# Cross attention: queries of two token tiles projected together, as three fp32r terms of 256 columns

**Trace summary.** The page is one execution under the profiler, slowest core; times in us unless marked ns, Lnnn a source line. Parts: engine busy times, 40 slices in busy tenths (PEclk is TensorE's granted clock), DMA queues, the critical chain, the costliest instruction groups (busy, mean ns, idle before and its releaser), DMA issues. The chain is left out here.

```text
span 1202.1 us, 31291 instructions
## 1 busy us (share of the span) xinstructions
PE 1152.7 (96%) x10592; PEld 968.5 (81%) x10592; DVE 890.6 (74%) x1996; ACT 587.0 (49%) x1785; POOL 623.5 (52%) x764
## 2 busy tenths in 40 slices
PE   7999999999999999999998799999999999789998
PEld 6868878888787887888876688878878888689998
DVE  5466878778787787877875897778777788556774
ACT  3444444444444444444454566666766667612221
POOL 0277656566565665656664665545554546312221
PEclk9999999999999999999998999999999999899999
DMA  9512111121111111121121300000000000000000
GB/s 346 190 54 72 54 55 52 54 70 53 54 53 58 66 53 54 53 63 60 53 68 39 140 2 1 1 2 2 1 2 1 2 1 1 1 2 18 17 17 19
DMA packets 26535, 57.23 MB, mean 48 GB/s; under 512 B 3136, under 2 KB 7616, under 8 KB 24768
## 3 DMA queue, kind: packets, MB, share of 16 engines
q1 hardware_dynamic: 26432, 55.96, 14.3%
HBM read 53.86 MB, written 2.10 MB: 47 GB/s over the span
## 5 line engine op out<-in xcount | busy, mean ns | idle before, releaser
L806 PE MATMUL ps<-rounded 128*128 128x256 f32 (+1 forms) x992 | 292.9, 295 | 6.3 <-issue 2.9
L807 PE MATMUL ps<-rounded 128*128 128x256 f32 (+1 forms) x992 | 283.1, 285 | 0.0
L808 PE MATMUL ps<-rounded 128*128 128x256 f32 (+1 forms) x992 | 283.0, 285 | 0.0
L513 POOL TENSOR_TENSOR words<-words 128x384 f32<-128x384 f32 x128 | 132.1, 1032 | 219.6 <-DVE words L1232 218.9
L647 ACT ACTIVATE words<-ps,words 128x257 f32<-128x257 f32 x256 | 119.5, 472 | 212.3 <-DVE words L1215 212.3
L868 PEld LDWEIGHTS ps<-words 128*128 128x128 f32 x1536 | 182.5, 192 | 42.6 <-issue 32.9
L806 PEld LDWEIGHTS ps<-rounded 128*128 128x128 f32 x992 | 187.6, 189 | 34.8 <-issue 31.1
L868 PE MATMUL ps<-words 128*128 (+1 forms) x1536 | 209.1, 284 | 0.0
L808 PEld LDWEIGHTS ps<-rounded 128*128 128x128 f32 x992 | 188.1, 190 | 1.5
L807 PEld LDWEIGHTS ps<-rounded 128*128 128x128 f32 x992 | 188.0, 189 | 1.4
L737 ACT COPY words<-ps 32x256 f32<-32x256 f32 x256 | 93.0, 363 | 59.2 <-PE ps L1018 56.9
(11 more groups left out here) (110 smaller groups left out, 2323.3 us busy)
## 6 DMA issues: line engine op xcount, KB each, us to landing
words<-in_kvT SPq DMA_DIRECT2D x64, 257.0 KB, 2.7
words<-in_kvn SPq DMA_DIRECT2D x64, 256.0 KB, 2.9
words<-in_pairs SPq DMA_DIRECT2D x8, 1024.0 KB, 7.0
words<-in_x SPq DMA_DIRECT2D x2, 1024.0 KB, 9.5
words<-in_qS SPq DMA_DIRECT2D x1, 2048.0 KB, 9.5
words<-in_gu SPq DMA_DIRECT2D x2, 1024.0 KB, 9.2
words<-in_oS SPq DMA_DIRECT2D x1, 2048.0 KB, 7.8
out<-words SPq DMA_DIRECT2D x8, 256.0 KB, 2.1
```

What stands on the lines that cost most here:

```text
L513: nc.gpsimd.tensor_tensor(m1[:, i], m1[:, i], m2[:, i], ALU.add).then_inc(rope_added, 1)
L806: nc.tensor.matmul(o, wh, xh, start=first and j == 0, stop=False)
L807: nc.tensor.matmul(o, wh, xl, start=False, stop=False)
L808: ins = nc.tensor.matmul(o, wl, xh, start=False, stop=last and j == n - 1)
```

**Starting point.**

| | before |
|---|---|
| median of three runs | 1203.85 us |
| profiled execution, its own time | 1203.85 us |
| profiled execution, span | 1202.1 us |
| PE busy | 1152.7 us, 96% |
| DVE busy | 890.6 us, 74% |
| POOL busy | 623.5 us, 52% |
| ACT busy | 587.0 us, 49% |
| granted TensorE clock, mean | 0.988 |

**Computes.**

```python
def xattn(hidden_q, kv_c, Wq, w_kc_q, w_kc_kv, W_qr, W_kr, Wo):
    q_hk = (hidden_q @ Wq.T).reshape(B, S, 16, 128)
    q_big = einsum('bshk,hkq->bshq', q_hk, w_kc_q)          # 192 wide
    q_big = rope(q_big)
    kv_r = rope(kv_c)
    q_r = einsum('bshq,hqr->bhsr', q_big, W_qr)
    k_r = einsum('bld,hdr->bhlr', kv_r, W_kr)
    attn = softmax(einsum('bhsr,bhlr->bhsl', q_r, k_r))
    ctx_c = einsum('bhsl,bld->bhsd', attn, kv_r)
    ctx = einsum('bhsd,hkd->bhsk', ctx_c, w_kc_kv)
    return ctx.transpose(0, 2, 1, 3).reshape(B, S, 2048) @ Wo.T
x = x + xattn(layernorm(x), ctx_512, ...)
x = x + self_attention(layernorm(x), ...)
x = x + ffn(x)
```

**Change tried.** The projection of a pair is now made for two token tiles together by `product`, from high and low parts of the folded weights (`A[0]`, `A[1]`) and of the normalised tokens (`hU`). The work of one pair is a unit of two items: the even item projects the first 128 of the 384 rows, the odd item the other 256, for 256 tokens. The rope follows the same division. The context queries of a pair are made once per unit, 256 wide, at the end of the even item. The low part of the folded weights is a subtraction on VectorE in the fold; the parts of the tokens are a copy on ScalarE and a subtraction on GpSimd, once in two tiles. The order of items within a tile and the loads of keys and rows follow the new order, two tiles of queries are projected ahead of the loop, and the last two tiles have no projection. The diff, cut to its core:

```diff
-        A = carve(KD, XP, CH * P)
+        A = [rplace(a0, KD, XP, CH * P), rplace(ARENA, KD, XP, CH * P)]
+        top[0] += KD * XP * CH * P
...
-            return ps[:, i, 0:CH * P]
+            return ps[:, 1, :] if i else ps[:, 0, 0:FT]
         def SC(t, p):
-            return ps[:, 0:2, 0:L] if is_tile(t, NT - 1) and p % 2 else ps[:, 2:4, 0:L]
+            late = is_tile(t, NT - 1) or is_tile(t, NT - 2)
+            return ps[:, 0:2, 0:L] if late and p % 2 else ps[:, 2:4, 0:L]
         TR = ps[:, 4:6, 0:(LC + 1) * P]
-        QT = ps[:, 6, :]
+        QT = ps[:, 6, 0:FT]
+        OPX = ps[:, 6, FT:FT + D]
...
-        def q_part(q, p, par):
-            pp = (p + 7) % 8
-            return q[:, 1 - par if p else par, pp // 4, :, 32 * (pp % 4):32 * (pp % 4) + 32]
+        def q_part(p, tp):
+            j = (4 * (tp % 2) + (p - 1) // 2 + 7) % 8
+            par = tp // 2 if tp % 2 == 0 and p == 1 else 1 - tp // 2
+            return xq[:, par, j // 4, :, 32 * (j % 4):32 * (j % 4) + 32]
+        def x_item(p):
+            return 2 * (p // 4) + p % 2, p % 4 // 2
+        def pre_units(step, first, end):
+            for j in range(first, end):
+                for i in range(2):
+                    step(j // 4 - 2, 2 * (j % 4) + i, True, False, False, 2 + j // 4)
         def x_tiles(eng, step):
-            for p in range(XP):
-                step(0, p, True, True, False, 0)
-            with eng.Fori(0, NT // 2 - 1) as h:
-                for par in (1, 0):
+            for t in range(4):
+                for p in range(XP):
+                    step(t, p, True, True, t > 0, t, t // 2)
+            with eng.Fori(0, 2) as h:
+                for tp in range(4):
                     for p in range(XP):
-                        step(2 * h + 2 - par, p, True, True, True, par)
-            for p in range(XP):
-                step(NT - 1, p, False, True, True, 1)
+                        step(4 * h + 4 + tp, p, True, True, True, tp, 2 * h + 2 + tp // 2)
+            for t in range(NT - 4, NT):
+                for p in range(XP):
+                    step(t, p, t < NT - 2, True, True, t % 4, t // 2)
...
+            def split_x_lo(d, par):
+                pool.wait_ge(x_hi, d + 1)
+                nc.gpsimd.tensor_tensor(hU[par][:, 1], hnT[:, :, bass.ds(d * FT, FT)], hU[par][:, 0],
+                                        ALU.subtract).then_inc(x_lo, 1)
...
+                        pool.wait_ge(rope_mul, n + 17)
+                        cols = slice(FT, CH * FT) if i else slice(0, FT)
+                        nc.gpsimd.tensor_tensor(m1[:, u, cols], m1[:, u, cols], m2[:, cols], ALU.add).then_inc(rope_added, 1)
...
-                def take_queries():
-                    if (p and has_q) or (not p and has_a):
-                        act.wait_ge(qt_done, n + 8)
-                        nc.scalar.copy(q_part(xq, p, par), QT[:, 0:P].rearrange("p (b s) -> p b s", b=BT)).then_inc(q_ready, 1)
+                if i and (has_q or is_tile(t, NT - 2) and p == 1) and not (is_tile(t, -2) and p == 1):
+                    act.wait_ge(qt_done, 4 * t + (p - 1) // 2 + 8)
+                    nc.scalar.copy(q_part(p, tp), QT.rearrange("p (b s) -> p b s", b=2 * BT)).then_inc(q_ready, 1)
...
+                at_least(pe, fold_lo, min(2 * XP, 2 * ((i - FB) // 4) + min(2, (i - FB) % 4 + 1)))
...
-                    pe.wait_ge(q_ready, 8 * t + 4 * (p % 2) + 4)
-                    if p % 2 == 0:
-                        pe.wait_ge(kz_roped, 4 * t + p // 2 + 1)
-                    if is_tile(t, NT - 1) and p:
-                        pe.wait_ge(exp_done, 2 * n - 2)
+                    b, half = x_item(p)
+                    if tp % 2 == 0:
+                        pe.wait_ge(q_ready, 4 * t + 4 * half + 4)
+                    if half == 0:
+                        pe.wait_ge(kz_roped, 4 * t + b + 1)
+                    if is_tile(t, NT - 2) and p == 1:
                         pe.wait_ge(rope_mul, XP * NT)
-                    else:
-                        at_least(pe, exp_done, 2 * n)
+                    at_least(pe, exp_done, 2 * n - 2 if is_tile(t, NT - 1) or is_tile(t, NT - 2) and p else 2 * n)
                     for e in range(2):
                         rows = slice(64 * e, 64 * e + 64)
-                        last = nc.tensor.matmul(SC(t, p)[:, e], xq[rows, par, p % 2, p // 2], KT[rows, p // 2],
+                        last = nc.tensor.matmul(SC(t, p)[:, e], xq[rows, tp // 2, half, 4 * (tp % 2) + b], KT[rows, b],
                                                 start=True, stop=True)
                     last.then_inc(sc_done, 1)
-                def context_queries():
-                    if (p and has_q) or (not p and has_a):
-                        pe.wait_ge(rope_added, n + 8)
-                        at_least(pe, q_ready, n + 7)
-                        if p == 2 and has_prev:
-                            pe.wait_ge(op_evac, t)
-                        for c, e in ((0, 0), (1, 1), (2, 0), (2, 1)):
-                            last = nc.tensor.matmul(QT[64 * e:64 * e + 64, 0:P], SM[:, (p + 7) % 8, c, 64 * e:64 * e + 64],
-                                                    m1[:, 1 - i, c * P:(c + 1) * P], start=c < 2, stop=c == 2)
-                        last.then_inc(qt_done, 1)
                 if has_q:
-                    at_least(pe, rope_mul, n + 7)
-                    if is_tile(t, -1):
-                        pe.wait_ge(fold_evac, 4 * p + 4)
-                        pe.wait_ge(lnT_evac, 1)
-                for c in range(CH):
-                    if p == 0 and c == 2:
-                        context_queries()
-                    if has_q:
-                        tok = bass.ds((t + 1) * P, P)
+                    j = 4 * (tp % 2) + p // 2
+                    at_least(pe, rope_mul, n + 15)
+                    if isinstance(t, int) and t < 0:
+                        if i == 0:
+                            pe.wait_ge(fold_evac, 4 * j + 4)
+                            pe.wait_ge(fold_lo, 2 * j + 2)
+                            pe.wait_ge(x_lo, 1)
+                    elif tp % 2 == 0 and p == 0:
+                        pe.wait_ge(x_lo, d + 2)
+                    x = hU[1 - tp // 2]
+                    for c in (1, 2) if i else (0,):
                         cols = slice(c * P, (c + 1) * P)
-                        for kc in range(KD):
-                            last = nc.tensor.matmul(QB(i)[:, cols], A[:, kc, p, cols], hnT[:, kc, tok],
-                                                    start=kc == 0, stop=kc == KD - 1)
-                if has_q:
+                        last = product(QB(i)[:, (c - i) * FT:(c - i + 1) * FT],
+                                       [(A[0][:, kc, j, cols], A[1][:, kc, j, cols]) for kc in range(KD)],
+                                       [(x[:, 0, kc], x[:, 1, kc]) for kc in range(KD)])
                     last.then_inc(qb_done, 1)
...
+                if i == 0 and (has_q or is_tile(t, NT - 2) and p == 0) and not (is_tile(t, -2) and p == 0):
+                    j = (4 * (tp % 2) + p // 2 + 7) % 8
+                    pe.wait_ge(rope_added, n + 16)
+                    at_least(pe, q_ready, 4 * t + p // 2 + 7)
+                    if p == 2 and has_prev:
+                        pe.wait_ge(op_evac, t)
+                    for c, e in ((0, 0), (1, 1), (2, 0), (2, 1)):
+                        last = nc.tensor.matmul(QT[64 * e:64 * e + 64], SM[:, j, c, 64 * e:64 * e + 64],
+                                                m1[:, 1 - p // 2 % 2, c * FT:(c + 1) * FT], start=c < 2, stop=c == 2)
+                    last.then_inc(qt_done, 1)
...
-                    dve.wait_ge(qb_done, n + 9)
-                    at_least(dve, rope_added, n + 7)
-                    at_least(dve, qt_done, n + 7)
-                    q = QB(i).rearrange("p (c b s) -> p c b s", c=CH, b=BT)
-                    r1v = m1[:, i].rearrange("p (c b s) -> p c b s", c=CH, b=BT)
-                    r2v = m2[:, i].rearrange("p (c b s) -> p c b s", c=CH, b=BT)
-                    cos = XCOS.unsqueeze(2).to_broadcast([P, CH, BT, 32])
-                    sin = XSIN.unsqueeze(2).to_broadcast([P, CH, BT, 32])
+                    dve.wait_ge(qb_done, n + 17)
+                    at_least(dve, rope_added, n + 15)
+                    u = p // 2 % 2
+                    if i == 0:
+                        at_least(dve, qt_done, 4 * t + p // 2 + 7)
+                    cols, cs, m = (slice(FT, CH * FT), slice(1, CH), CH - 1) if i else (slice(0, FT), slice(0, 1), 1)
+                    q, r1v, r2v = (v.rearrange("p (c b s) -> p c b s", c=m, b=2 * BT)
+                                   for v in (QB(i), m1[:, u, cols], m2[:, cols]))
+                    cos = XCOS[:, cs].unsqueeze(2).to_broadcast([P, m, 2 * BT, 32])
+                    sin = XSIN[:, cs].unsqueeze(2).to_broadcast([P, m, 2 * BT, 32])
...
             for p in range(XP):
+                for kc in range(KD):
```

(165 more changed lines are left out.)

2 lines of the change are left out of this document (removed).

**After the run.** The kernel now needs 0.71% more time.

| | before | after |
|---|---|---|
| median | 1203.85 us | 1211.15 us (1209.25 to 1215.95) |
| ratio of after to before | | 1.0071, 95% interval 1.0049 to 1.0094 |
| span of the profiled execution | 1202.1 us | 1209.3 us |
| from the start to the first output projection (it stands in tile 1) | 109.3 us | 126.2 us |
| from there, twelve tiles | 449.7 us | 446.0 us |

The places are read from the starts of the output projection (L877 before, L923 after), which TensorE does once a tile. So the start is 16.9 us longer, twelve tiles of the loop gain 3.7 us, and the rest gains 6.0 us: together 7.2 us more.

What follows compares the result with a forecast made beforehand. The prediction took TensorE to bound the cross attention. Its terms were 47 us saved, less 14 for waits, 4 in the last tiles and 1 at the start: 28 us faster, so 1176 us, range 1154 to 1194.

Steps and rivals of the forecast that it cites:

- The bound: Cross attention loop: TensorE bounds it, its matmuls following each other with hardly a gap, an item taking 4.07 us.
- The price of the projection: Loop: two tiles' projections of one pair need 18 matmuls, 2.14 us in place of 2.88, 47 us less for 128 items.
- The waits for VectorE: Three in eight loop items, where VectorE has layer norm steps: TensorE waits longer, 1 us per tile, 14 us in all.
- The start: Ahead of the loop: two tiles' projections, sixteen subtractions and held banks cost about 1 us net beyond work moved there.
- The last tiles: Last two tiles, without projection: scores, maximum, exponential and copies set the pace, losing about 4 us of TensorE's gain.
- The rival: Loop: VectorE sets the item at 4 us, gaining nothing; longer start costs 9 us: 1213 us; chance of slower 0.08.

**Why the prediction was wrong.**

The prediction was 1176 us, 28 us faster: 47 us less work of TensorE, 14 lost to waits for VectorE in the loop, 4 in the last tiles, 1 at the start. Measured were 1211.15 us, 7 us slower. The direction was wrong too.

**The main cause** is that TensorE's saving in the loop was real but spent again, on waits for VectorE, while the start grew by 17 us. TensorE's bare work, which is a tile's time without its waits, fell from 36.75 to 34.3 us a tile. But the tile itself fell only from 37.4 to 36.7, since in three places of each tile TensorE then waited for VectorE (0.97 + 0.67 + 0.45 us), and a jump back and low clock took another 6 us of the loop. With VectorE's layer norm steps left out, the changed kernel's tile fell to 35.0 us and the kernel by 21.8 us to 1189.31; the same removal took 13.9 us off the kernel before, to 1190.45. That the two meet shows the second half: even without these steps the change gains only 1 us, as its 17.2 us in twelve tiles stand against 15.6 lost at the start.

Point by point:

- **The bound.** "TensorE bounds the cross attention" held for the kernel before: without the layer norm steps its trace lists no wait of TensorE in twelve tiles of 36.75 us. It stopped being the whole truth with the change, as the prediction said it would in three items of eight.
- **The price of the projection** was too low: 18 matmuls at 0.119 us, 2.14 us, were taken from a long row of fp32r matmuls. In the loop they come in groups of 12 and 6 between fp32 work, and the first of each group costs 0.22 us: 1.54 + 0.82 = 2.36 us. That leaves a saving of 4 x (2.88 - 2.36) = 2.1 us a tile. Another 0.4 came from where the prediction had nothing: in every second item the values' eight matmuls (L954, L911 before) take 0.44 us to the next start and not 0.54. A tile saves 2.45 us of bare work, not 2.96; in sixteen tiles 39 us, not 47.
- **The waits for VectorE** were in the right items (3 to 5 of a tile, by the layer norm steps) and too small: 1 us a tile was forecast. Against bare work the waits grew from 37.4 - 36.75 = 0.7 us to 36.7 - 34.3 = 2.4, so 1.7 us a tile and some 20 us in twelve tiles.
- **Not thought of: a long loop body and the clock.** The loop of two tiles became one of four. At its jump back TensorE stood 2.8 us and that tile took 41.0 us; another took 38.3 at a lower granted clock. Together they cost 6.0 us of the twelve tiles. The Trainium skill says in "Runtime: NRT & Kernel Launch" (Instruction fetch mechanics) that a taken branch to a page of code that isn't at hand waits for its fetch. The trace agrees: the wait had no releaser, and it was gone with the loop written out. That kernel was no faster (1214.26 us), as five tiles instead of one then ran at a lower clock behind the waits for VectorE.
- **The start** is the term that was furthest off: it was counted as 1 us beyond the work that moved there, and that rested on no row. The whole start grew by 16.9 us, in four parts. The third fold began 3.1 us later, behind TensorE's wait of 6.2 us for a subtraction that stood behind the token statistics and the wait for the tables in VectorE's order; the kernel before waits 2.4 us there, for its first rows. The six pairs from there to the fold of the keys' weights took 6.2 us more, since a pair with the projections and context queries of two tiles takes 6.94 us and with those of one 5.71. From there to the first scores it was 10.7 us more (19.7 and not 9.1): the last two pairs, a wait of 2.8 us for GpSimd, and TensorE at half its clock behind it (0.50 from 75 to 80 us). From the first scores to tile 1's output projection 3.1 us came back. With all sixteen subtractions left out the start was only 2.5 us shorter, since 4.0 us of waits for the normalised rows came in place of the 6.2: the first of these rows can't be written before the tables have landed, at 16.3 us, in either kernel. No run took that wait away.
- **The last tiles** were to give back what had moved ahead, but for 4 us. Behind tile 13 the kernel gained 6.0 us with the layer norm steps and nothing without them (638.3 us in both). From the output projection in tile 14 to that in tile 15 it took 34.6 us without any projection of queries, 34.1 before with those of six of eight items. TensorE waits there 4.4 us for VectorE, which also splits the self attention's weights, and 1.4 for ScalarE, and the granted clock is 0.85 where it was 1.00. So the second tile's projections, by an estimate 8 x (6.94 - 5.71) = 9.8 us at the start, were paid there and hardly saved here. That is read from the traces; no run isolates it.
- **The rival** named (VectorE sets the item at 4 us, the start costs 9 us, 1213 us) came within 2 us of the time, in good part by luck. Its mechanism was half of it: VectorE held TensorE in three items of a tile, not on average. The start cost 16.9 us and not 9, and the loop and the last tiles, which it gave nothing, gave 9.7 back.

In numbers, the 35 us between forecast and result are: 8 of TensorE's price, some 8 of waits in the loop (14 forecast, some 22 over thirteen tiles), 6 of the jump and the clock, and what is left, 13, for the start and the last tiles together.

What stays open: why the clock falls behind the waits in some tiles and not in others, and how the start's time divides among its waits, its low clock and its work, since each wait that was taken away let the next one show.

**What to carry to other kernels.**

When the bounding engine is made 7% lighter, look at the items in which the second engine has its extra work, not at its average: VectorE was busy 78% of the loop before the change, and still held TensorE in three places of each tile. Work that is moved ahead of a loop is saved behind it only if its engine still sets the pace there. At the start it can meet queues that were in nobody's way, so read what stands in each queue before the new instruction, waits for transfers included. A price taken from a long row of equal matmuls has to be checked at the boundary to another kind.

**What the runs showed of the hardware.**

- The first fp32r matmul of 256 columns behind fp32 work has 0.22 us to the next start; within the group it is 0.12.
- VectorE's Newton step on one column takes 0.16 us, or 1.08 when it meets GpSimd's two-input operation on 512 columns, which takes 1.27: it ends with it.
- At the jump back of a loop body of four tiles TensorE stood for 2.8 us with no releaser; the body of two tiles in the kernel before shows no such wait.
- Three waits of 0.69, 0.45 and 1.05 us within 5 us were followed by a granted clock of 0.62 over 4 us in some tiles, which then took 1.6 us longer, and by no fall in others. With the jump's wait of 2.8 us gone, five tiles showed the fall and not one, and nothing was gained.
